# Low parts of the first four token tiles from TensorE and ScalarE, and the first value weights loaded ahead of the fourth token tile

### What is the reference?

```python
x = L0_attn_x                                   # (2, 1024, 512) float32
x = x + _layernorm(_L0_attn_ref(_layernorm(x), W_Q, W_K, W_V, W_O))   # 16 heads of 128, causal
x = x + _layernorm(_L0_ffn_ref(_layernorm(x), w1, w3, w2))            # ternary weights, silu gate

# attention
q = einsum('bsd,hed->bhse', x, W_Q); k = einsum('bsd,hed->bhse', x, W_K); v = einsum('bsd,hed->bhse', x, W_V)
scores = einsum('bhse,bhme->bhsm', q, k) / sqrt(128)
z = einsum('bhsm,bhme->bhse', softmax(where(causal, -1e9, scores)), v)
out = einsum('bhse,hde->bsd', z, W_O)
```

### Which lines change?

TensorE transposes tiles 0 to 3 a second time, into another bank, and adds minus the high part there by a matmul with a negated identity (`x_minus_hi`); ScalarE copies the difference out as the low part (`x_less`), so VectorE's subtraction is left for tiles 4 to 7 only. The first value weights are loaded ahead of the fourth token tile. The lists of the engines are put in another order: ScalarE does the first weight half ahead of the high part of tile 1, tile 7 is normalised by VectorE, and TensorE transposes tile 2 inside the value products and tiles 6 and 7 inside the first keys.

```diff
-XBANKS = 5
-AWAIT = 10, 2, 1, 4
+AWAIT = 10, 1, 1, 2
+SUMS_OF = 4
-VECTOR_NORMS, SCALAR_NORMS = (0, 1, 2, 3, 6), (4, 5, 7)
+VECTOR_NORMS, SCALAR_NORMS = (0, 1, 2, 3, 6, 7), (4, 5)
...
+        minus = y_rows[:, 0, 0, 0, :]
...
-        xbank = tp + score
+        xbank = tp + tp + tp + score[0:2]
+        lobank = score + accum[2:3]
...
-            for n in range(4):
+            for n in range(3):
                 load_x(n)
             for half in range(2):
                 load_first_v(half)
-            for n in range(4, 6):
+            for n in range(3, 6):
                 load_x(n)
...
+            def x_less(n):
+                act.wait_ge(s_xless, n + 1)
+                nc.scalar.activation(x_cols(1, n), lobank[n][:, :].rearrange("p (c q) -> p c q", c=C), ACT.Copy
+                                     ).then_inc(s_xlo, 1)
...
+            act.wait_ge(s_const, 2)
+            nc.scalar.activation(minus, identity[:, :], ACT.Copy, scale=-1.0).then_inc(s_minus, 1)
             x_hi(0)
+            first_v_hi(0)
             x_hi(1)
+            x_less(0)
+            first_v_hi(1)
             x_hi(2)
-            first_v_hi(0)
-            first_v_hi(1)
+            x_less(1)
+            x_less(2)
+            first_kq_hi(0)
             x_hi(3)
-            first_kq_hi(0)
+            x_less(3)
+            result_hi(("V", 0, 0))
+            first_kq_hi(1)
             x_norm(4)
             x_norm(5)
-            result_hi(("V", 0, 0))
-            x_norm(7)
-            x_hi(4)
-            first_kq_hi(1)
-            for n in range(5, KT):
+            for n in range(4, KT):
                 x_hi(n)
...
             x_statistics(0, 1)
             x_statistics(1, 1)
             early_norm(0)
+            early_norm(1)
             x_statistics(2, 1)
-            early_norm(1)
-            x_lo(0)
+            first_v_lo(0)
             early_norm(2)
+            first_v_lo(1)
             x_statistics(3, 1)
-            x_lo(1)
-            x_lo(2)
+            x_statistics(4, 1)
             early_norm(3)
-            first_v_lo(0)
-            first_v_lo(1)
-            x_statistics(4, 2)
-            x_lo(3)
+            x_statistics(5, 1)
             x_statistics(6, 2)
+            first_k_lo()
             early_norm(6)
+            early_norm(7)
+            for n in range(SUMS_OF, KT):
+                x_lo(n)
             result_lo(("V", 0, 0))
-            first_k_lo()
-            for n in range(4, KT):
-                x_lo(n)
...
-                if n >= XBANKS:
-                    pe.wait_ge(s_xlo, n - XBANKS + 1)
+                if n >= 6:
+                    pe.wait_ge(s_xlo, n - 5)
+                elif n >= 2:
+                    pe.wait_ge(s_xhi, n - 1)
...
+                if n < SUMS_OF:
+                    for c in range(C):
+                        nc.tensor.matmul(lobank[n][:, c * P:(c + 1) * P], xin[:, n, c * P:(c + 1) * P], identity[:, :],
+                                         start=(c == 0), stop=False, is_transpose=True)
+
+            def x_minus_hi(n):
+                pe.wait_ge(s_minus, 1)
+                pe.wait_ge(s_xhi, n + 1)
+                nc.tensor.matmul(lobank[n].rearrange("p (c q) -> p c q", c=C), minus, x_cols(0, n), start=False, stop=True
+                                 ).then_inc(s_xless, 1)
...
-            for n in range(3):
-                keep_busy(AWAIT[n])
-                x_transpose(n)
-            keep_busy(AWAIT[3])
-            first_values(0, range(2))
+            keep_busy(AWAIT[0])
+            x_transpose(0)
+            keep_busy(AWAIT[1])
+            x_transpose(1)
+            x_minus_hi(0)
+            keep_busy(AWAIT[2])
+            x_minus_hi(1)
+            first_values(0, range(1))
+            x_transpose(2)
+            first_values(0, range(1, 3))
+            x_minus_hi(2)
+            first_values(1)
+            first_values(2, range(2))
             x_transpose(3)
-            first_values(0, range(2, 3))
-            for tile in range(1, HK):
-                first_values(tile)
-            for n in range(4, KT):
+            first_values(2, range(2, 3))
+            x_minus_hi(3)
+            first_values(3)
+            for n in range(4, 6):
                 x_transpose(n)
             pe.wait_ge(s_k0, 1)
-            keys(("K", 0, 0))
+            pe.wait_ge(s_xlo, HK)
+            keys(("K", 0, 0), range(0, 1))
+            x_transpose(6)
+            x_transpose(7)
+            keys(("K", 0, 0), range(1, C))
```

More of the change, by code:

```diff
@@ L317, in block_kernel @@
         s_xt, s_xhi, s_xlo = sem("s_xt"), sem("s_xhi"), sem("s_xlo")
+        s_minus, s_xless = sem("s_minus"), sem("s_xless")
         s_kq_in, s_kq_hi, s_kq, s_k0 = sem("s_kq_in"), sem("s_kq_hi"), sem("s_kq"), sem("s_k0")
@@ L675, in x_hi @@
                 act.wait_ge(s_xt, n + 1)
-                nc.scalar.activation(x_cols(0, n), xbank[n % XBANKS][:, :].rearrange("p (c q) -> p c q", c=C), ACT.Copy
+                nc.scalar.activation(x_cols(0, n), xbank[n][:, :].rearrange("p (c q) -> p c q", c=C), ACT.Copy
                                      ).then_inc(s_xhi, 1)
+            def x_less(n):
+                act.wait_ge(s_xless, n + 1)
+                nc.scalar.activation(x_cols(1, n), lobank[n][:, :].rearrange("p (c q) -> p c q", c=C), ACT.Copy
+                                     ).then_inc(s_xlo, 1)
             def kq_hi(n):
@@ L830, in x_lo @@
                 dve.wait_ge(s_xhi, n + 1)
-                nc.vector.tensor_tensor(x_cols(1, n), xbank[n % XBANKS][:, :].rearrange("p (c q) -> p c q", c=C),
+                nc.vector.tensor_tensor(x_cols(1, n), xbank[n][:, :].rearrange("p (c q) -> p c q", c=C),
                                         f32(x_cols(0, n)), ALU.subtract).then_inc(s_xlo, 1)
@@ L1093, in x_transpose @@
                     pe.wait_ge(s_xn, SCALAR_NORMS.index(n) + 1)
-                if n >= XBANKS:
-                    pe.wait_ge(s_xlo, n - XBANKS + 1)
+                if n >= 6:
+                    pe.wait_ge(s_xlo, n - 5)
+                elif n >= 2:
+                    pe.wait_ge(s_xhi, n - 1)
                 for c in range(C):
-                    ins = nc.tensor.transpose(xbank[n % XBANKS][:, c * P:(c + 1) * P], xin[:, n, c * P:(c + 1) * P],
-                                              identity[:, :])
+                    place, tile = xbank[n][:, c * P:(c + 1) * P], xin[:, n, c * P:(c + 1) * P]
+                    ins = nc.tensor.transpose(place, tile, identity[:, :])
                 ins.then_inc(s_xt, 1)
+                if n < SUMS_OF:
[7 more added lines that the diff above has]
+                                 ).then_inc(s_xless, 1)
             def take_turn(op):
@@ L1107, in take_turn, with keys @@
                     pe.wait_ge(s_acc_free, done(RING[at - 2]))
-            def keys(op):
+            def keys(op, chunks=range(C)):
                 head, half = op[1], op[2]
-                if op in RING:
+                if op in RING and 0 in chunks:
                     take_turn(op)
-                for c in range(C):
+                for c in chunks:
                     for n, (a, b) in enumerate(TERMS):
@@ L1117, in keys @@
                                                stop=(c == C - 1 and n == 2))
-                ins.then_inc(s_acc, 1)
+                if C - 1 in chunks:
+                    ins.then_inc(s_acc, 1)
             def queries(op):
```

### What did one profiled run look like?

One profiled execution on the slowest core, in us unless ns is written; L12 is line 12 of the kernel. 1 busy time (PEld: TensorE's weight loads), 2 busy tenths in 40 slices (PEclk: granted clock), 3 DMA queues, 4 the chain that ended last, 5 costly groups with the idle time before them and its releaser, 6 DMA issues.

```text
span 354.8 us, 5274 instructions; the slowest of 8 cores (353.7 to 354.8 us)
## 1 busy us (share of the span) xinstructions
PE 345.0 (97%) x1980; PEld 299.8 (85%) x1980; DVE 261.9 (74%) x562; ACT 159.0 (45%) x334; POOL 92.7 (26%) x80
## 2 busy tenths in 40 slices
PE   7899999999999999999999999999999999999993
PEld 6888889889888898889888898898888978978872
DVE  6865495989762677866879678767797578778983
ACT  2485572447262352663442636443626345333320
POOL 4362840244221042412240412242401201211001
PEclk9999999999999999999999999999999999999998
DMA  6997285221962021222130011330110300920001
GB/s 189 317 259 220 92 264 151 59 75 46 262 194 78 2 78 32 69 63 87 60 91 0 30 61 59 91 89 1 36 54 2 89 0 15 262 84 0 0 2 59
DMA packets 9097, 32.13 MB, mean 91 GB/s; under 512 B 1136, under 2 KB 1264, under 8 KB 8304
## 3 DMA queue, kind: packets, MB, share of 16 engines
q1 hardware_dynamic: 9072, 31.79, 30.6%
HBM read 31.26 MB, written 0.52 MB: 90 GB/s over the span
## 4 chain that ended last, share of the span: by engine, by line
PE 91%; DVE 3%; DMA 2%; ACT 1%; issue 1%; SPq 0%; POOLq 0%; POOL 0%; DVEq 0%
PE score L1115 12%; PE accum L1115 12%; PE score L1191 9%; PE accum L1141 9%; PE accum L1127 6%; PE tp L1257 4%; PE tp L1209 4%; PE score L1397 4%; PE accum L1300 3%; PE tp L1300 3%; DMA raw_v<-wv 2%; PE tp L1259 2%; PE accum L1230 2%; PE accum L1425 2%; PE accum L1169 2%; PE score L1230 2%
## 5 line engine op out<-in xcount | busy, mean ns | idle before, releaser
L608 POOL TENSOR_TENSOR w_kqo<-raw_kqo,w_kqo 128x512 fp32r<-128x512 f32 x16 | 20.8, 1297 | 143.7 <-ACT w_kqo L685 143.7
L745 ACT ACTIVATE probs<-score,small 128x512 f32<-128x512 f32 x48 | 32.8, 687 | 55.5 <-DVE small L944 39.4
L1115 PE MATMUL score<-tokens,w_kqo 128*128 128x512 f32 x192 | 47.5, 396 | 0.0
L1115 PE MATMUL accum<-tokens,w_kqo 128*128 128x512 f32 x192 | 46.3, 390 | 0.0
L1115 PEld LDWEIGHTS accum<-tokens,w_kqo 128*128 128x128 f32 x192 | 36.0, 188 | 7.6
L1115 PEld LDWEIGHTS score<-tokens,w_kqo 128*128 128x128 f32 x192 | 35.1, 188 | 6.9
L598 POOL TENSOR_TENSOR w_kqo<-raw_kqo,w_kqo 128x1024 fp32r<-128x1024 f32 x14 | 33.6, 2398 | 13.4 <-ACT w_kqo L681 13.4
L1191 PE MATMUL score<-keys,qt 128*128 128x512 f32 x144 | 36.5, 396 | 0.3 <-DVE qt L838 0.2
L1141 PE MATMUL accum<-w_v,tokens 128*128 128x512 f32 x144 | 33.5, 391 | 0.0
L1191 PEld LDWEIGHTS score<-keys,qt 128*128 128x128 f32 x144 | 26.2, 188 | 6.7 <-DVE qt L838 0.7
L1141 PEld LDWEIGHTS accum<-w_v,tokens 128*128 128x128 f32 x144 | 26.8, 188 | 5.5
(11 more groups left out here) (165 smaller groups left out, 750.3 us busy)
## 6 DMA issues: line engine op xcount, KB each, us to landing
raw_kqo<-wkqo SPq DMA_DIRECT2D x14, 512.0 KB, 4.3
ternary_f<-w SPq DMA_DIRECT2D x2, 2816.0 KB, 13.7
raw_kqo<-wkqo SPq DMA_DIRECT2D x18, 256.0 KB, 2.9
raw_v<-wv SPq DMA_DIRECT2D x7, 512.0 KB, 4.2
ternary_f<-x SPq DMA_DIRECT2D x8, 256.0 KB, 7.9
ternary_f<-w SPq DMA_DIRECT2D x1, 1536.0 KB, 11.7
tokens_f<-w SPq DMA_DIRECT2D x1, 1536.0 KB, 9.7
ternary_f<-w SPq DMA_DIRECT2D x1, 1280.0 KB, 8.9
```

The source lines that it names most:

```text
L608: nc.gpsimd.tensor_tensor(w_kqo[:, n % 2, 1, 2 * D:3 * D], raw_kqo[:, 2 * D:3 * D], f32(w_kqo[:, n % 2, 0, 2 * D:3 * D]), ALU.subtract).th ...
L745: nc.scalar.activation(probs[:, PLACES[n]:PLACES[n] + HALF], score[n][:, :], ACT.Exp, bias=negmax[:, t:t + 1], scale=1.0 if n == 1 else -1 ...
L1115: ins = nc.tensor.matmul(bank(op)[:, :], w_kqo[:, head % 2, a, c * E:(c + 1) * E], xnt[:, b, c, half_of(half)], start=(c == 0 and n == 0), ...
```

### How fast was the old version?

| | |
|---|---|
| Time, median of 3 runs | 356.83 us (356.73 to 381.53) |
| Profiled execution, its time | 356.66 us |
| Its span, slowest core | 354.8 us (353.7 to 354.8 over the cores) |
| TensorE (PE) busy | 345.0 us, 97% |
| VectorE (DVE) busy | 261.9 us, 74% |
| ScalarE (ACT) busy | 159.0 us, 45% |
| GpSimd (POOL) busy | 92.7 us, 26% |
| Share of the chain that ended last | PE 91%, DVE 3%, DMA 2%, ACT 1%, issue 1% |

### What was predicted before the run?

TensorE was taken to bound the opening: start -0.7, added work +2.0, stalls +0.75, +0.15 and +1.3, less 0.3 us of small gaps, gave +3.2 us on 356.8, so 360.0 us, range 357.6 to 362.2.

### What happened to the run time?

New time over old: 1.0052, so slower.

The changed kernel takes 358.80 us (median of 4 runs, 358.43 to 359.12); the kernel before, run beside it, 356.89 us. The ratio is 1.0052, 95% interval 1.004 to 1.0065: slower by 1.9 us, clear of noise, and within 2%. In some executions the cores of one die run slow at a lower granted clock; the ratios here, and the times of the experiments, are of the other executions.

The account below looks back on a forecast made before the run.

Parts of the forecast that it names:

- the shift at the queries: End of first queries on TensorE, 24.84 us before the change: what delays it should delay the kernel's end by as much.
- the added work: TensorE once values run: 1.3 us of transposes for tiles 2 and 3 plus 0.7 us for three 512-column matmuls, +2.0 us.
- the wait behind ScalarE's list: TensorE, done with values at 20.5 us, stalls 1.3 us net for ScalarE's serial work, which runs to 22.2 us.
- a stall of 0.15 us: A stall of +0.15 us in the prediction's sum, given no place in the kernel.
- the start: Opening before value products: first weight half earlier, at 9.80 instead of 10.44 us; -0.7 us in the sum, gaining little.
- a stall on the second half of the weights: Early value products: second weight half, two more ScalarE operations behind, ready at 12.3 us; TensorE stalls 0.75 us.
- the fourth token tile's moment: Opening loads: the first weight half takes the fourth token tile's slot, 9.80 us instead of 10.44 us.
- the slower clock: Value products: TensorE idles about 2.4 us before them and may run them at the lower clock, giving 362 us.
- The other terms: TensorE behind the start: added work +2.0, stalls +0.15 and +1.3, less 0.3 us of earlier small gaps.

### Why was the prediction right, and which of its terms were off?

**The main cause.** The change put more between the start of the value products and the first queries than it gained in front of them. On the profiled cores the run of values (from the first product on the second half of the weights) starts 1.07 us earlier (10.69 instead of 11.76 us) and then needs 14.23 instead of 11.42 us to reach the queries, 2.81 us more. Two costs make this up, and they add: work for TensorE inside the run, and waits for ScalarE's and VectorE's reordered lists. With the second transposes and negated matmuls of tiles 2 and 3 alone left out (1.34 us of work), 1.24 us came back; with two norms and one subtraction moved forward in their lists, 1.33 us; with both, 2.55 us, and seven of the eight cores of the profiled execution ended at 353.4 to 354.1 us, ahead of the 353.7 to 354.8 us of the kernel before.

The account closes to within 0.1 us against the seven cores of the kernel before that had no wait in this stretch (10.93 us; the profiled one had lost 0.49 us there). It is 3.30 us more: 1.34 us is that work, 0.44 us the first transposes of tile 2, which had stood ahead of the values, 1.33 us the waits that moving the norms and the subtraction removed, and 0.21 us a wait for tile 3's copy by ScalarE. The 0.44 and 0.21 us are read from the trace; no run isolates them. Behind the queries all kernels take 331.4 to 331.9 us to the end of the span.

The new order alone is no gain either. With the low parts made by VectorE again and all else as in the change the kernel took 357.64 us: 1.2 us less than with the change, but not below the kernel before (ratio 1.0016), although the run of values began at 9.68 us on one core; TensorE then waited for VectorE, 0.64 us the longest.

**Right: the shift at the queries reaches the end whole.** The prediction said that what delays the first queries delays the end by as much. Queries +1.74 us, span +1.8 us, time +1.9 us.

**Nearly right: the added work.** The prediction had 1.3 us of transposes and 0.7 us for three negated matmuls, 2.0 us. In the trace four transposes take 0.43 to 0.44 us and a negated matmul 0.23 us where it does not wait; only two of the matmuls stand behind the start of the run, so 1.31 + 0.46 = 1.8 us.

**Right in kind: the wait behind ScalarE's list.** The prediction said that the low part of tile 3, the V result, the weight split and the two norms would run one after another and hold TensorE for 1.3 us net. They ran so from 17.38 to 20.40 us, and moving the norms and VectorE's subtraction ahead gave back 1.33 us. But about 1.0 us of this came from the norms; the rest was a wait whose cause the prediction did not name: the first queries reuse a bank that VectorE's low part of the V result must free, and that subtraction had gone behind four token tiles. Its sum has a stall of 0.15 us without a reason, and that the 1.3 us were met so closely is partly luck. The Trainium skill, "Perfetto Trace Analysis", Optimization Strategies, says that where the matmul engine stands idle for others, those engines on the critical path are the ones to improve; moving the norms agrees, with TensorE's work unchanged and the time 1.4 us lower (357.41 against 358.80 us).

**Off: the start, most of what made the forecast 1.2 us too long.** The sum has -0.7 us for an earlier start and +0.75 us for a stall on the second half of the weights, no gain in all. Measured, the run of values began 1.07 us earlier. The prediction took the fourth token tile's moment, 9.80 us, as the one at which the first weight half would now be there, and had the second half ready at 12.3 us; the first half's copy began at 8.52 us (7.62 to 8.63 us over the cores), and the products on the second half at 10.69 us. The idea was sound, the row was not: the 9.80 us came from the profiled core of the kernel before, where the fourth token tile landed at 9.78 us, while on the seven other cores of the same execution it landed at 7.43 to 8.35 us. The weight half in its place landed at 7.56 to 8.61 us, so it did take over the slot. With the loads alone put back it landed at 8.59 to 9.93 us and the run of values began 0.9 us later (median). The kernel then took 361.37 us, 2.6 us more than with the change, but most of that was the slower clock below.

The other terms, +3.15 us for the stretch behind the start (2.0 + 0.15 + 1.3 - 0.3), came to 2.81 us. The prediction is also not consistent with itself here: a second half ready at 12.3 us would be 0.54 us later than the 11.76 us of before, which its sum does not contain.

**Not in this change: the slower clock.** The prediction gave 362 us for the case that TensorE idles about 2.4 us before the values and runs them at 1.2 GHz. It idled 1.13 us and the granted clock stayed at 1.00. With the loads put back a like case came about on three of eight cores: core 1 had waited 1.92 us and then read 0.54 and 0.56 between 12 and 15.8 us, which cost it 1.6 us against core 2. The Trainium skill, "TensorE: Matmul & The Clock Gate", Part 1, has the clock at one of two levels, 1.2 and 2.4 GHz, with the lower as the default that activity lifts; the readings near 0.5 and at 1.00 agree.

### What carries over to other kernels?

Moving work to the engine that bounds a stage is paid in full, and the engine that it relieves gives nothing back there unless the bounding engine was waiting for it: name that wait before the move, and cost the bounding engine's added instructions against it. When several engines each work through a fixed list, ask of every operation on a new list who waits for it: here the norms that TensorE needed next stood behind a result and a weight split that nobody needed yet, for about 1.0 us, and one subtraction behind four others for 0.3 us more. When a forecast rests on one landing time, read it on all cores: here the profiled core's fourth transfer landed 1.4 us or more behind those of the seven others, and taking it for the rule cost the forecast its early start.

### What did the runs show of the hardware?

TensorE's clock in the opening can fall to half before the value products, and differs from core to core in one run. With the loads put back, cores 0, 1 and 7 had waited 1.78, 1.92 and 1.46 us for the high part of tile 1 and fell to a granted clock of 0.50 to 0.54 from 12 to 14 us; the other five had waited 0.75 to 1.38 us and did not. Without the second transposes of all four tiles, four of eight cores fell to it. The idle time alone does not sort the cores of that run: from 7.00 to 10.74 us core 6 was busy for 1.69 us and kept full clock, core 7 for 2.10 us and fell. With the second transposes left out for tiles 2 and 3 only, so that those of tiles 0 and 1 still ran ahead of the values, no core fell. Work that looks like pure cost before the first products may thus also have kept the clock up; each of these is one execution, and with the low parts by VectorE, again without any second transposes, only one core of eight fell.

The fourth of the loads issued 0.47 us apart, 256 KB each, landed at 7.43 to 9.78 us over the eight cores of one execution before the change and at 7.56 to 8.61 us after it.
